# Four graph layers: nodes dealt to partitions by fours, adjacency turned by row tile, two norm outputs on GpSimd, new orders

**Profiler page.** The page is one execution under the profiler, slowest core; times in us unless marked ns, Lnnn a source line. Parts: engine busy times, 40 slices in busy tenths (PEclk is TensorE's granted clock), DMA queues, the critical chain, the costliest instruction groups (busy, mean ns, idle before and its releaser), DMA issues.

```text
span 129.5 us, 2335 instructions; the slowest of 8 cores (126.4 to 129.5 us)
## 1 busy us (share of the span) xinstructions
PE 110.0 (85%) x780; PEld 68.0 (53%) x780; DVE 94.1 (73%) x269; ACT 77.4 (60%) x175; POOL 52.8 (41%) x105
## 2 busy tenths in 40 slices
PE   6955959999999989999759679999999999999500
PEld 2333824476666444635426247867688754468200
DVE  0007948999998957799779948752896884598990
ACT  4208659885955168436574497479899245554370
POOL 8680033007594042940030044868899963000000
PEclk9997699999999999999999999999999999999965
DMA  4899999810000000000000000000000000000014
GB/s 107 127 279 304 269 322 348 286 75 16 3 5 3 3 0 0 0 0 5 0 0 0 0 0 8 0 0 0 5 0 0 0 0 5 0 0 0 0 45 119
DMA packets 4895, 7.55 MB, mean 58 GB/s; under 512 B 370, under 2 KB 2674, under 8 KB 4756
## 3 DMA queue, kind: packets, MB, share of 16 engines
q1 hardware_dynamic: 4884, 7.41, 19.7%
HBM read 6.89 MB, written 0.52 MB: 57 GB/s over the span
## 4 chain that ended last, share of the span: by engine, by line
PE 39%; DVE 13%; issue 12%; ACT 12%; DMA 9%; POOL 9%; SPq 3%; POOLq 0%; DVEq 0%
PE psum L1352 12%; DMA w_raw<-in_weights_dram 9%; PE psum L1347 6%; PE psum L1348 6%; PE psum L1342 2%; PE psum L1343 2%; ACT w_hi L614 2%; DVE stats L1003 2%; DVE row L1050 2%; POOL rstd L508 2%; ACT two L753 2%; DVE at_lo L1156 1%; PE psum L1338 1%; PE psum L1337 1%; PE psum L1336 1%
## 5 line engine op out<-in xcount | busy, mean ns | idle before, releaser
L1347 PE MATMUL psum<-h_hi,w_hi 128*128 128x256 f16 (+1 forms) x52 | 11.7, 274 | 0.0
L1348 PE MATMUL psum<-h_hi,w_lo 128*128 128x256 f16 (+1 forms) x52 | 11.7, 272 | 0.0
L416 POOL TENSOR_TENSOR a_lo<-a_in,a_hi 128x512 f16<-128x512 f32 x8 | 10.0, 1268 | 2.2 <-ACT a_hi L614 2.2
L416 POOL TENSOR_TENSOR pair_lo<-two,pair_hi 128x512 f16<-128x512 f32 x2 | 2.3, 1152 | 18.6 <-ACT pair_hi L753 10.3
L708 ACT ACTIVATE pair_hi<-row,shift,rstd 128x128 f16<-128x128 f32 x16 | 6.6, 486 | 5.0 <-POOL shift L510 3.7
L1342 PE MATMUL psum<-at_hi,pair_hi 128*128 128x512 f16 x24 | 9.1, 380 | 0.5 <-ACT pair_hi L722 0.5
L1352 PE MATMUL psum<-at_hi,pair_lo 128*128 128x512 f16 x32 | 9.2, 379 | 0.0
L614 ACT ACTIVATE w_hi<-w_raw 128x384 f16<-128x384 f32 (+6 forms) x11 | 6.4, 610 | 4.6 <-DMA w_raw<-in_weights_dram 2.5
L1343 PE MATMUL psum<-at_lo,pair_hi 128*128 128x512 f16 x24 | 9.1, 379 | 0.0
L1067 DVE TENSOR_REDUCE row<-psum 128x128 f32<-128x896 f32 x8 | 8.6, 1080 | 0.0
L614 ACT ACTIVATE pair<-psum 128x256 f16<-128x256 f32 (+1 forms) x10 | 3.8, 416 | 6.2 <-PE psum L1352 6.2
(11 more groups left out here) (259 smaller groups left out, 359.6 us busy)
## 6 DMA issues: line engine op xcount, KB each, us to landing
w_raw<-in_weights_dram SPq DMA_DIRECT2D x1, 1088.0 KB, 15.0
at_in<-in_adjT_dram SPq DMA_DIRECT2D x4, 256.0 KB, 7.8
at_in<-in_adjT_dram SPq DMA_DIRECT2D x2, 512.0 KB, 13.0
a_in<-in_adj_dram SPq DMA_DIRECT2D x2, 512.0 KB, 11.3
w_raw<-in_weights_dram SPq DMA_DIRECT2D x1, 642.0 KB, 14.2
row<-in_x_dram SPq DMA_DIRECT2D x2, 256.0 KB, 9.2
out_dram<-row SPq DMA_DIRECT2D x4, 128.0 KB, 1.9
w_raw<-in_weights_dram SPq DMA_DIRECT2D x1, 448.0 KB, 12.3
```

The costliest lines, as they stand in the source:

```text
L416: return nc.gpsimd.tensor_tensor(dst, src, hi, ALU.subtract)
L1347: nc.tensor.matmul(dst, weights[0], hi, start=start, stop=False)
L1348: nc.tensor.matmul(dst, weights[1], hi, start=False, stop=False)
```

**Timings so far.**

| what | value |
|---|---|
| time, median of 3 runs | 130.86 us (130.46 to 132.17) |
| the profiled execution, its own time | 131.3 us |
| its span on the slowest core | 129.5 us (cores 126.4 to 129.5) |
| TensorE matmul busy | 110.0 us, 85% |
| VectorE busy | 94.1 us, 73% |
| ScalarE busy | 77.4 us, 60% |
| GpSimd busy | 52.8 us, 41% |
| DMA | 4895 packets, 7.55 MB, 2674 of them under 2 KB |

**Reference program.**

```python
x = layernorm(x + max over 7 relations of (A_r @ (x @ W_r + edge_r)) + b)   # adj, its transpose, shifts, identity
x = layernorm(x + lrelu(gcn(bn(lrelu(gcn(bn(x), adj, w1))), adj, w2)) + gcn(bn(x), adj, w_skip))
x = layernorm(x + relu(((1 + eps) * x + adj @ x) @ W1 + b1) @ W2 + b2)
# then conv (17 taps along the nodes), exp(-distance) * messages, a GRU gate over both
x = layernorm(x + gru(concat(relu(conv(x)), nmp), x))

# edge_r = einsum('rd,rdo->ro', W_edges, W[:, F:]), 7 relations, 16 by 128 each
```

**Patch.**

- Nodes are dealt: partition p of tile t now holds node 4p + t. x and the adjacency tiles are loaded that way, and operands that have nodes in their columns are read (or written) with a step of four columns. The layer-0 bias is loaded in four transfers.
- The adjacency of graph 0 is turned by row tile: step m takes only the loaded tile m and writes a block into all four banks.
- The edge factors are loaded as pairs; VectorE multiplies them into the edge weights, and two matmuls against ones replace the seven.
- The float32 outputs of the first two layer norms are computed by GpSimd instead of VectorE.
- The lists of stages of all five engines have a new order. The heads of three lists are shown; those of ScalarE and VectorE are reordered in the same manner.

```diff
-        edge_w_sb, edge_f_sb = (graph[k].hid[0:REL].rearrange("p k n -> p (k n)")[:, 0:NREL * C]
-                                .rearrange("p (r c) -> p r c", r=NREL) for k in range(2))
+        edge_w_sb, edge_sb = (graph[k].hid[0:REL].rearrange("p k n -> p (k n)")[:, 0:NREL * C]
+                              .rearrange("p (r c) -> p r c", r=NREL) for k in range(2))
+        edge_f_sb, edge_ones = sb("edge_f", [REL, NREL, 2]), sb("edge_ones", [REL, P])
...
-                t, rows = slice(some[0], some[-1] + 1), slice(some[0] * P, (some[-1] + 1) * P)
-                sp.dma_start(dst[:, t], src[g, rows].rearrange("(t p) m -> p t m", p=P)).then_inc(loaded, 16)
+                t = slice(some[0], some[-1] + 1)
+                sp.dma_start(dst[:, t], src[g].rearrange("(p t) m -> p t m", t=T)[:, t]).then_inc(loaded, 16)
...
-                sp.dma_start(graph[g].x_in, x[g].rearrange("(t p) c -> p t c", p=P)).then_inc(x_loaded[g], 16)
+                sp.dma_start(graph[g].x_in, x[g].rearrange("(p t) c -> p t c", t=T)).then_inc(x_loaded[g], 16)
...
-                sp.dma_start((edge_w_sb, edge_f_sb)[k], edges[k]).then_inc(s["edges_loaded"], 16)
+                sp.dma_start(*((edge_w_sb, edges[0]), (edge_f_sb[:], edges[1][:, :, 0:2]))[k]).then_inc(s["edges_loaded"], 16)
...
-                sp.dma_start(bias_sb[:, NB:], biases[:, NB:]).then_inc(s["rel_b_loaded"], 16)
+                rows = P // T
+                for k in range(T):
+                    part = biases[:, NB + k * C:NB + (k + 1) * C].rearrange("(p t) c -> p t c", t=T)
+                    sp.dma_start(rel_b[k * rows:(k + 1) * rows], part).then_inc(s["rel_b_loaded"], 16)
...
-                (at_load, 0, 0), (consts_load,), (edges_load, 0), (edges_load, 1), (x_load, 0), (at_load, 0, 1),
-                (at_load, 0, 2), (at_load, 0, 3), (x_load, 1), (w_rel_load,), (at_load, 1, 0), (at_load, 1, 1),
-                (w_gcn_load,), (rel_b_load,), (bias_rows_load,), (a_load, 0), (w_back_load, 0), (a_load, 1),
-                (w_back_load, 1), (w_back_load, 2), (store, 0, 0), (store, 0, 1), (store, 1, 0), (store, 1, 1)])
+                (edges_load, 0), (edges_load, 1), (at_load, 0, 1), (at_load, 0, 0), (consts_load,), (x_load, 0),
+                (at_load, 0, 2), (at_load, 0, 3), (bias_rows_load,), (x_load, 1), (at_load, 1, 0), (w_rel_load,),
+                (a_load, 0), (w_gcn_load,), (a_load, 1), (w_back_load, 0), (at_load, 1, 1), (w_back_load, 1),
+                (rel_b_load,), (w_back_load, 2), (store, 0, 0), (store, 0, 1), (store, 1, 0), (store, 1, 1)])
...
+            def normalize(b, k, dst, src, some):
+                for t in some:
+                    ins = p.tensor_scalar(dst[:, t], src[:, t], b.rstd[k][:, t:t + 1], b.shift[k][:, t:t + 1],
+                                          ALU.mult, ALU.add)
+                return ins
+
+            def x1(g):
+                b = graph[g]
+                pool.wait_ge(s["x1_norm_done"], g + 1)
+                normalize(b, 0, b.x1, b.y1, range(T)).then_inc(s["x1_done"], 1)
+
+            def x2(g):
+                b = graph[g]
+                pool.wait_ge(s["x2_norm_done"], g + 1)
+                normalize(b, 1, b.x2, b.y2, range(T)).then_inc(s["x2_done"], 1)
...
-                (constants,), (idents,), (vectors,), (x_scaled_last,), (x_lo_last,), (gcn_fold,), (x_and_bias, 0),
-                (w_gcn_lo,), (weights_lo, 3), (weights_lo, 4), (x_and_bias, 1), (norm_power, 0, 0),
-                (norm_power, 1, 0), (sums_of_taps, 0), (gin_diagonal,), (weights_lo, 5), (sums_of_taps, 1),
...
+                (constants,), (idents,), (vectors,), (x_scaled_last,), (x_lo_last,), (gcn_fold,), (w_gcn_lo,),
+                (x_and_bias, 0), (norm_power, 0, 0), (x1, 0), (weights_lo, 3), (x_and_bias, 1), (gin_diagonal,),
+                (norm_power, 1, 0), (x1, 1), (x2, 0), (sums_of_taps, 0), (weights_lo, 4), (weights_lo, 5),
+                (weights_lo, 6), (hidden_lo_first, 0), (x2, 1), (sums_of_taps, 1), (hidden_lo_first, 1), (h1_sum, 0),
...
-                act.wait_ge(s["a_psum"], t + 1)
+                act.wait_ge(s["a_psum"], T)
...
-                act.wait_ge(s["edge_psum"], NREL)
+                act.wait_ge(s["edge_psum"], 2)
...
+            def edge_product():
+
+                v.memset(edge_ones[:], 1.0).then_inc(s["edge_scaled"], 1)
+                dve.wait_ge(s["edges_loaded"], 2 * 16)
+                v.tensor_tensor(edge_sb, edge_w_sb, edge_f_sb[:, :, 0:1].to_broadcast([REL, NREL, C]), ALU.mult)\
+                    .then_inc(s["edge_scaled"], 1)
...
-                v.tensor_copy(graph[g].xT_whole, graph[g].bank[2 + g].bitcast(F16)).then_inc(s["xT_done"], 1)
+                v.tensor_copy(graph[g].xT_whole, graph[1].bank[2 + g].bitcast(F16)).then_inc(s["xT_done"], 1)
...
-            def x1(g):
-                b = graph[g]
-                dve.wait_ge(s["x1_norm_done"], g + 1)
-                x1_at[g] = step(normalize(b, 0, b.x1, b.y1, range(T)))
-
             def x1_lo(g):
                 b = graph[g]
                 dve.wait_ge(s["x1_hi_done"], T * (g + 1))
-                dve.wait_ge(dve_step, x1_at[g])
+                dve.wait_ge(s["x1_done"], g + 1)
...
-            def x2(g):
-                b = graph[g]
-                dve.wait_ge(s["x2_norm_done"], g + 1)
-                normalize(b, 1, b.x2, b.y2, range(T)).then_inc(s["x2_done"], 1)
...
-                v.tensor_copy(graph[g].right_rows[:], graph[g].bank[3].bitcast(BF16)[KD_RIGHT:KD_RIGHT + KD, 0:N])\
+                rows = graph[g].bank[3].bitcast(BF16)[KD_RIGHT:KD_RIGHT + KD, 0:N]
+                v.tensor_copy(graph[g].right_rows[:].rearrange("k (q t) -> k q t", t=T),
+                              rows.rearrange("k (t q) -> k q t", t=T))\
                     .then_inc(s["right_done"], 1)
...
+                return part.rearrange("p (q t) -> p t q", t=T)[:, t]
+
+            def block(part, t):
                 return part[:, t * P:(t + 1) * P]
             def nodes(pair, t):
-                return pair[0][:, t * P:(t + 1) * P], pair[1][:, t * P:(t + 1) * P]
-
-            def warm_up(count):
+                return tile(pair[0], t), tile(pair[1], t)
+
+            def warm_up(count, bank=1):
                 pe.wait_ge(s["zeros_done"], 1)
                 for _ in range(count):
-                    nc.tensor.matmul(graph[0].bank[3], zeros[:, 0:P], zeros[:], start=True, stop=True)
+                    nc.tensor.matmul(graph[0].bank[bank], zeros[:, 0:P], zeros[:], start=True, stop=True)
             def warm_late(count):
                 pe.wait_ge(s["a_hi_done"], T)
                 pe.wait_ge(s["a_lo_done"], T)
-                warm_up(count)
-
-            def transpose_a(t):
-
-                for part in range(T):
-                    pe.wait_ge(at_loaded[0][part], 16)
+                warm_up(count, 3)
+
+            def transpose_a(m):
+
+                pe.wait_ge(at_loaded[0][m], 16)
                 pe.wait_ge(s["consts_loaded"], 16)
-                if t == 2:
-                    pe.wait_ge(s["xT_done"], 1)
-                for m in range(T):
-                    last = nc.tensor.transpose(a_bank(t)[:, m * P:(m + 1) * P],
-                                               graph[0].at_in[:, m, t * P:(t + 1) * P], ident_f)
+                for t in range(T):
+                    last = nc.tensor.transpose(tile(a_bank(t), m),
+                                               tile(graph[0].at_in[:, m], t), ident_f)
                 last.then_inc(s["a_psum"], 1)
             def transpose_x(g):
@@ -1396,23 +1418,24 @@
                 pe.wait_ge(s["idents_done"], 2)
                 pe.wait_ge(s["x_hi_done"], g + 1)
                 pe.wait_ge(x_lo_done[g], 1)
-                if g == 1:
-                    pe.wait_ge(s["rel_rows_done"], 1)
+                pe.wait_ge(s["rel_rows_done"], 1)
                 for k in range(2):
                     for t in range(T):
-                        last = nc.tensor.transpose(b.bank[2 + g].bitcast(F16)[:, (T * k + t) * P:(T * k + t + 1) * P],
+                        last = nc.tensor.transpose(graph[1].bank[2 + g].bitcast(F16)[:, (T * k + t) * P:(T * k + t + 1) * P],
                                                    b.x[k][:, t], ident_h[:])
                 last.then_inc(s["xT_psum"], 1)
             def edge_terms():
-                pe.wait_ge(s["edges_loaded"], 2 * 16)
-                for r in range(NREL):
-                    nc.tensor.matmul(graph[1].bank[2 + r // 4][:, (r % 4) * C:(r % 4 + 1) * C], edge_f_sb[:, r],
-                                     edge_w_sb[:, r], start=True, stop=True).then_inc(s["edge_psum"], 1)
+                pe.wait_ge(s["edge_scaled"], 2)
+                scaled = edge_sb.rearrange("p r c -> p (r c)")
+                for k, cols in enumerate((slice(0, 4 * C), slice(4 * C, NREL * C))):
+                    nc.tensor.matmul(graph[1].bank[2 + k][:, 0:cols.stop - cols.start], edge_ones[:], scaled[:, cols],
```

(62 more changed lines are left out.)

152 lines of the change are left out of this document (61 added, 91 removed).

**Effect.** New time over old: 1.0071, so slower.

The changed kernel took 131.79 us (median of 20 runs) where the kernel before took 130.77 us (20 runs): a ratio of 1.0071, with an interval of 1.0045 to 1.0097. It is slower by 0.7%, about 0.9 us; 127.4 us was forecast. The profiled execution took 132.57 us, with a span of 130.8 us on its slowest core (127.5 to 130.8 us over the eight).

The account below looks back on a forecast made before the run. TensorE was taken to bound most of the kernel's length; 130.9 - 2.5 (start) - 1.5 (middle) + 0.5 (waiting for both halves) = 127.4 us, range 123.8 to 131.0.

Parts of the forecast that it names:

- The start: Kernel start: loading adjacency ahead of x moves most of 3.3 us of turning into TensorE's idle time; 2.5 us gained.
- The edge product: Early on VectorE: the edge product adds about 1.1 us, counted within the middle's net gain of 1.5 us.
- The middle: 60 to 75 us: normalizing, 5.5 us, leaves VectorE for GpSimd; with the new orders, 1.5 us gained.
- Waiting for both halves: Products over every fourth column wait for both high-part halves, 370 ns for each of four, partly hidden; 0.5 us lost.
- The rival: Strided stationary reads or GpSimd's slower normalizing make TensorE wait in every stage: 134.5 us; slower by over 2%, chance 0.10.
- The clock: Granted clock low, 0.62, in part of 12 to 16 us; nothing was counted for it.

**Why the prediction was wrong.**

The forecast was 127.4 us, 3.5 us faster, with 131.0 as the upper end; measured were 131.79 us against 130.77, 0.7% slower.

**The main cause.** What the change computes costs more than what it hides, and the largest cost that was isolated is 24 small products of the third layer that now write every fourth column. With these alone writing neighbouring columns again, the ratio of the changed kernel fell from 1.0071 (1.0045 to 1.0097) to 1.0013 (0.9986 to 1.0040): without them it is no slower than before, and no faster. The forecast gains did not appear beside them. Dealt nodes, turning by row tile and the paired edge factors, with the lists in their old order and the normalizing on VectorE, took 133.06 us against 130.98, a ratio of 1.0160. With those products and also the seven edge matmuls as before in that kernel, the ratio was 1.0026, within an interval that holds no difference (0.9986 to 1.0065). So the two made 1.3%, about 1.7 us. Against it, the changed kernel is 0.9% faster with GpSimd's normalizing than with it on VectorE (133.26 us, ratio 1.0163), for a reason that is TensorE's clock at least in part. The new orders gave nothing in time (1.0160 with the old ones, 1.0163 with the new ones, both on VectorE). What is left is the 0.7%.

**The cost that was not in the sum: own-term products at a step of four columns.** The forecast looked for a cost of the dealt nodes on the reading side only, in the stationary operand, and in waits. It missed the writing side. The third layer adds each node's own term by 24 products of 128 columns, in `gin_aggregate` and `gin_aggregate_lo`. No line of theirs is in the diff; the helper that names their output now gives every fourth float32 of a PSUM bank. One started every 0.055 us before and every 0.107 us after, the matrix, the count and the granted clock of 1.00 around them being the same. 24 times 0.053 us is 1.3 us of TensorE. 0.8 us of it came back in the kernel's time when these products alone wrote neighbouring columns, with intervals that just don't touch. In the timelines it is graph 0 that loses: from its second norm to x3, the output of the third layer, it takes 15.8 us, and 15.3 with these products put back, while graph 1's slower products are covered by waits (16.0 and 15.9 us). The Trainium skill, in "Advanced Engine Details and Errata", section "Memory Cachelines", says that PSUM is accessed in lines of 8 bytes and that every two consecutive elements should be contiguous. For these products the trace agrees: at a step of 16 bytes the rate is half. For the float32 turning products, which write with the same step, it shows no such loss.

**The start, forecast at -2.5 us: failed.** The step read: the turning of the adjacency, 3.3 us, moves into 2.78 us of idle time of TensorE. It did move: the first turning product starts at 9.1 us instead of 11.3, and the last ends at 13.4 instead of 14.5 (medians of the eight cores). But nothing behind it came earlier: the first relation product starts at 24.0 us against 23.7, and the first high part behind graph 0's first norm at 38.5 us in both kernels. The change of loop order that lets a tile be turned as it lands also makes each bank complete only with the last tile. Before, each bank was finished in turn, and ScalarE took the first at 12.4 us; now it takes the first at 13.6. The forecast also took TensorE for busy nearly throughout from 16 us on; on the slowest core of the kernel before it was busy 1.99 us of the 3.4 up to 19.4 us, and waited there for ScalarE's high part of the turned adjacency:

```profile
19.24 0.39 PE L1429 MATMUL psum<-a_hi,pair_hi 128*128 128x512 f16 x1 [1.41 <-ACT a_hi L618]
```

The turning ran at the low rate on all eight cores, with a median of 417 to 421 ns a product, where three cores had 272 or 273 ns before; on the slowest core it was 421 ns in both kernels, so this doesn't tell them apart there. The idle time also found a new owner, 2.4 us for the constants on the slowest core; from then on, 10.4 us, TensorE works until the first relation product at 24.1 us with 0.3 us of idle time. Loading the constants ahead of the adjacency began the turning at 7.3 us on one core, left its end at 13.5 us (median), and took 132.36 us. On three cores of the changed kernel the second half of the turning waited for tiles that had not landed, 1.4, 1.9 and 3.3 us, in a stretch where the DMA engines of the slowest core are at 0.90 to 1.05 of their time. The forecast had such a number in hand, 0.97, and still counted TensorE's idle time as the gain.

**The edge product, counted as 1.1 us of VectorE that the middle would absorb: right in size (1.08 us), in the wrong place.** It stands first in VectorE's list and TensorE's edge matmuls wait for it. With the old orders TensorE waited 2.37 us for it on the slowest core and the edge rows were complete at 9.3 us instead of 7.9 (medians), and the first relation product came 1.1 us later, 0.7 of which went away with the seven matmuls and the own-term products put back. The new load order hides this: the matmuls end at 7.3 us there (median), which is where that part of the new orders does pay. How much of the 1.3% belongs to it is taken from the difference only; it was not run by itself.

**The middle, forecast at -1.5 us for GpSimd's normalizing and the new orders together: not gained.** GpSimd took 1.7 us for a set of four tiles, and 2.1 us for one set of the four, where 1.9 us was forecast from a larger operation; one operation takes 470 ns in the mean, beside ScalarE's 482 ns. This size was right. The 1.2 us that the changed kernel loses when the normalizing goes back to VectorE look like the forecast gain, but that is luck in good part: up to graph 1's second norm the two kernels are level (69.1 and 68.8 us), and the difference arises behind it, where the clock differs. The new orders move the work about. From graph 0's first norm to graph 1's lie 8.7 us with the old orders and 11.0 with the new ones, both with VectorE, and 11.9 in the changed kernel; from x3 of graph 1 to the first result 40.8 us, 38.1 and 38.1. So x3 of graph 1 comes at 85.0 us instead of 81.4, and the stretch behind it, of which the forecast says nothing, makes up 2.5 us. The forecast added two savings to a middle otherwise unchanged. The other part is GpSimd's side effects. On the slowest core VectorE waited for it, and its next operation of 16-bit operands ran beside GpSimd's work. VectorE's timeline in the changed kernel, GpSimd's at the same time, and VectorE's in the kernel before, where GpSimd was idle between 32.8 and 34.4 us:

```profile
41.90 0.69 DVE L1119 TENSOR_TENSOR pair_lo<-row,pair_hi 128x512 f16<-128x512 f32 x1 [1.87 <-POOL row L505]
42.51 2.03 DVE L964 SCALAR_TENSOR_TENSOR rank_b<-bias_hi,const_sb,bias_sb 128x644 f16<-128x644 f16 x1
```

```profile
42.34 1.51 POOL L420 TENSOR_TENSOR w_lo<-w_raw,w_hi 128x640 f16<-128x640 f32 x1 [0.54 <-ACT w_raw L635]
43.81 1.86 POOL L538 TENSOR_TENSOR row<-row,bias_sb 128x512 f32<-128x512 f32 x1
```

```profile
33.21 0.88 DVE L936 SCALAR_TENSOR_TENSOR rank_b<-bias_hi,const_sb,bias_sb 128x644 f16<-128x644 f16 x1
```

The same operation takes 2.03 instead of 0.88 us. The Trainium skill, in "GPSIMD Engine Reference", section "Specifications", says that GpSimd shares its interfaces to SBUF with VectorE, with contention where VectorE has two SBUF inputs, as here. The trace agrees. Which of the two pays depends on which starts first: with the normalizing back on VectorE, this operation started 0.06 us ahead of GpSimd's and took 0.88 us on all eight cores, and GpSimd's took 2.08 us instead of 1.51:

```profile
42.41 0.88 DVE L947 SCALAR_TENSOR_TENSOR rank_b<-bias_hi,const_sb,bias_sb 128x644 f16<-128x644 f16 x1
```

```profile
42.47 2.08 POOL L420 TENSOR_TENSOR w_lo<-w_raw,w_hi 128x640 f16<-128x640 f32 x1 [2.39 <-ACT w_raw L618]
```

**Waiting for both halves, +0.5 us: did not appear.** TensorE's waits for the high parts that ScalarE takes in two halves come to 1.1 us on the slowest core (0.8 and 0.3 at two lines), and came to 1.4 us before.

**The rival, strided reads of the stationary operand: false.** A weight load of 128 by 128 fp16 with a step of four columns takes 113 ns in the changed kernel, against 98 ns with neighbouring columns before. But the products behind these loads start at the same distance in both, 0.11 us for 256 columns and 0.055 us for 128, so the longer loads are hidden. The rival had the right cause, a step of four, on the wrong side of the multiplier; it named 134.5 us, and the kernel with the slower GpSimd in it is the faster one.

**The clock, not counted: it moves the middle.** The granted clock of the slowest core was 0.62 from 12 to 16 us before and 1.00 there after, but the turning products gained nothing from it. In the middle it matters. With the new orders TensorE is busy 2.1 to 2.6 us of the 4 from 66 to 70 us, and 2.7 to 4.0 before. On the slowest core of the changed kernel the granted clock falls behind this, to 0.66 from 70 to 74 us, and graph 1 takes 17.2 us from its second norm to its x3, against 15.9 to 16.0 on the other seven cores. With the normalizing back on VectorE TensorE is busy 1.6 to 2.4 us of those 4, the clock falls on all eight cores, and they take 17.1 to 18.3 us; the mean granted clock over all runs and cores of that kernel is 0.956, and 0.965 for the changed kernel. With the old orders and VectorE no core falls. So the low stretch costs a core about 1.2 us, as much as GpSimd's normalizing seems to gain under the new orders. The new orders with VectorE may likewise have gained about that much and lost it again. The stretches are read from one execution of each kernel. No run holds the clock still, so these two shares stay unseparated; and since busier and idler cores overlap here (2.56 us on the core that fell, 2.10 to 2.52 on those that did not), what tips one core is not shown.

**What stays open.** What GpSimd's normalizing and the new orders give at the same clock. The edge product alone under the new orders was not tried, nor a kernel with GpSimd's normalizing well placed in the old lists: in the one that was run TensorE waited 3.6 us for a part that stood behind it in GpSimd's list, and it took 138.92 us. Constants first was slower by 0.6 us in the median. In its profiled execution the loss lies in the low stretch, which four cores had instead of one; whether it is so in each run isn't known.

**What to carry to other kernels.**

When a layout changes, go through every use of its helpers, not through the diff alone, and ask of each product which side gets the step: reading fp16 operands at a step of four columns cost the products nothing here, writing PSUM at a step of four float32 halved the rate of the fp16 products. Idle time ahead of an engine is a gain only if what consumes its result starts earlier; look at the time at which the first complete bank can be taken, and at which transfer lands last. Before a difference between two kernels is given to a stage, compare the granted clock core by core in the same stretch: here a stretch of low clock cost 1.2 us, as much as the stage that was to be priced. And the place of a stage in the list of the engine that takes it over can cost more than it gains: badly placed, GpSimd's normalizing made the kernel 5.9 us slower than with it on VectorE.

**What the runs showed of the hardware.**

- Fp16 matmuls of 128 columns whose output has a step of 16 bytes in PSUM start every 0.107 us, against 0.055 us with neighbouring columns. Float32 turning products of 128 columns are not slowed so: with the same step in their output, sixteen start within 1.8 us (14.3 to 16.1, granted clock 0.97, median 283 ns) in the kernel with the old orders; twelve with neighbouring columns take 1.50 us at 1.00 before, median 272 ns.
- A weight load of 128 by 128 that reads at a step of four columns is longer: 113 ns against 98 for fp16, and 195 ns at least against 138 at least for the float32 turning products. Both were hidden: the products behind the fp16 loads start as far apart as before (0.055 us for 128 columns).
- A granted clock of 1.00 does not say that TensorE runs at its upper level of 2.4 GHz. The changed kernel's four edge matmuls take 1.77 us on three cores and 3.35 us on four, with 1.00 granted from 4.4 to 6.4 us on all of these. Ahead of them eight products of 512 columns start about 0.43 us apart (3.60 us for the eight), and at 13.0 us two of the same form start 0.21 us apart (0.59 us for both). On the cores with 3.35 us the rate is that of the lower level, 1.2 GHz. The engine had stood idle from the start of the span to 1.18 us.
- A VectorE operation with two operands in SBUF took 2.3 times as long when GpSimd's had started 0.17 us ahead of it (2.03 against 0.88 us). When it started 0.06 us ahead of GpSimd's it took 0.88 us, and GpSimd's took 2.08 instead of 1.51 us.
- A stretch in which the granted clock of a core fell in the middle (0.66 from 70 to 74 us) cost it 1.2 to 1.3 us: graph 1 took 17.2 us from its second norm to its x3, against 15.9 to 16.0 on the cores at 1.00, in the same execution. With the constants loaded first it is 17.1 to 17.2 against 15.9 to 16.0, four cores each.
